# The second layer of the experts beside an LSTM: three units per slot early, instead of two and then one

## The diff under test

The list gives the number of expert units in each of the 32 slots of an iteration. The first layer stays in slots 0 to 9. The 20 units of the second layer move from slots 16 to 31 into slots 16 to 22. Their order is the same, and so are their operands, their banks and every wait. Counted from 0, the fourth units of the five experts (units 3, 7, 11, 15, 19) fall into slots 17, 19, 23, 27 and 31 before, and into slots 17, 18, 19, 21 and 22 after.

```diff
 BESIDE_LSTM = Experts([(layer, n) for layer in (W1, W2) for n in range(NET)],
-                      [2] * 10 + [0] * 6 + [2] * 4 + [1] * 12)
+                      [2] * 10 + [0] * 6 + [3] * 6 + [2] + [0] * 9)
```

## The program it belongs to

```python
x = x + attention(x, cond)          # 16 heads, a window of 3 tokens and one condition token
x = x + tanh_recurrence(x, cond)    # h = tanh(x_t @ Wx + h @ Wh + b), 256 steps
x = x + lstm(x, cond)               # 256 steps
# experts: 4 gated ones (512 hidden) and one shared, all of them computed for all tokens
for e in range(E):
    h = gelu(x @ ew1[e] + eb1[e])
    y = h @ ew2[e] + eb2[e]
    out = out + w_be[:, e] * mask[e] * y
x = x + out + gelu(x @ sw1 + sb1) @ sw2 + sb2
```

## Baseline

| what | value |
|---|---|
| median of 3 runs | 597.53 us (595.76 to 600.78) |
| the profiled execution: its own time, its span | 599.43 us, 597.6 us |
| TensorE matmul busy (PE) | 516.3 us, 86% |
| VectorE, ScalarE, GpSimd busy | 56%, 40%, 32% |
| mean granted TensorE clock | 0.643 |
| second-layer units into y_bank (L564) | 89.3 us in 280 records |
| chain that ended last | PE 56%, DVE 21%, ACT 10%, issue 7% |

### Profiler output for the unedited kernel

One profiled execution on the slowest core, in us unless ns is written; L12 is line 12 of the kernel. 1 busy time (PEld: TensorE's weight loads), 2 busy tenths in 40 slices (PEclk: granted clock), 3 DMA queues, 4 the chain that ended last, 5 costly groups with the idle time before them and its releaser, 6 DMA issues.

```text
span 597.6 us, 15682 instructions
## 1 busy us (share of the span) xinstructions
PE 516.3 (86%) x5315; PEld 400.7 (67%) x5315; DVE 333.2 (56%) x1728; ACT 238.0 (40%) x1312; POOL 189.7 (32%) x499
## 2 busy tenths in 40 slices
PE   6769699959997999799979999898979978987784
PEld 6246278447855896579657986687558866876574
DVE  1884236466657655665557555757566444444427
ACT  1101214232744265425543464336342733452244
POOL 0525654225342525251624242433334111100000
PEclk9955955555895559655975588557955555555557
DMA  7600000000000000000000000000000000000001
GB/s 240 203 9 0 1 1 2 1 1 4 1 2 1 3 2 2 3 2 0 0 0 0 0 0 0 0 1 2 2 1 3 2 1 2 3 1 2 1 0 37
DMA packets 8086, 8.00 MB, mean 13 GB/s; under 512 B 1751, under 2 KB 6492, under 8 KB 8028
## 3 DMA queue, kind: packets, MB, share of 16 engines
q1 hardware_dynamic: 8028, 7.26, 4.0%
HBM read 6.74 MB, written 0.52 MB: 12 GB/s over the span
## 4 chain that ended last, share of the span: by engine, by line
PE 56%; DVE 21%; ACT 10%; issue 7%; POOL 2%; DMA 2%; SPq 1%; ACTq 0%; DVEq 0%; POOLq 0%
PE gates_bank L521 8%; PE k_bank L489 7%; PE k_bank L466 6%; PE y_bank L564 5%; PE h_bank L552 5%; PE gates_bank L525 4%; DVE cell L1002 3%; DVE cell_prod L999 3%; ACT cell_bank L690 3%; PE y_bank L552 3%; PE k_bank L446 3%; DVE h_hi L1006 3%; PE gates_bank L505 3%; PE q_bank L484 2%; ACT cell L677 2%
## 5 line engine op out<-in xcount | busy, mean ns | idle before, releaser
L521 PEld LDWEIGHTS gates_bank<-h_hi,wl_parts 128*128 128x128 f16 x2040 | 86.7, 107 | 84.4 <-DVE h_hi L1006 79.9
L521 PE MATMUL gates_bank<-h_hi,wl_parts 128*128 128x4 f16 x2040 | 95.5, 169 | 40.7 <-DVE h_hi L1006 40.1
L765 POOL TENSOR_TENSOR r_lo<-r_full,r_hi 128x4 f16<-128x4 f32 x256 | 51.7, 202 | 222.9 <-ACT r_full L668 222.1
L999 DVE SCALAR_TENSOR_TENSOR cell_prod<-cell 128x8 f32<-128x8 f32 x256 | 48.5, 190 | 123.0 <-ACT cell L677 120.0
L677 ACT ACTIVATE cell<-gates_bank 128x16 f32<-128x16 f32 x256 | 47.0, 183 | 142.8 <-PE gates_bank L525 136.6
L564 PE MATMUL y_bank<-gel,fw_s 128*128 128x128 f32 x280 | 89.3, 440 | 0.2
L690 ACT ACTIVATE cell_bank<-cell 128x4 f32<-128x4 f32 x256 | 45.4, 177 | 90.5 <-DVE cell L1002 90.3
L1006 DVE SCALAR_TENSOR_TENSOR h_hi<-cell,cell_bank 128x4 f16<-128x4 f32 x256 | 40.4, 158 | 63.0 <-ACT cell_bank L690 63.0
L717 POOL TENSOR_TENSOR prod<-q_s,kd_s 128x384 f32<-128x384 f32 x64 | 64.0, 1003 | 25.9 <-ACT q_s L638 15.9
L564 PEld LDWEIGHTS y_bank<-gel,fw_s 128*128 128x128 f32 x280 | 66.7, 307 | 4.3 <-issue 3.3
L525 PE MATMUL gates_bank<-h_lo,wl_parts 128*128 128x4 f16 x1020 | 65.4, 169 | 0.0
(11 more groups left out here) (183 smaller groups left out, 926.7 us busy)
## 6 DMA issues: line engine op xcount, KB each, us to landing
fw_s<-in_fw SPq DMA_DIRECT2D x10, 256.0 KB
x_in<-in_xT SPq DMA_DIRECT2D x1, 512.0 KB, 3.6
wk_s<-in_wk SPq DMA_DIRECT2D x1, 512.0 KB, 4.3
wv_s<-in_wv SPq DMA_DIRECT2D x1, 512.0 KB, 5.5
wq_s<-in_wq SPq DMA_DIRECT2D x1, 512.0 KB, 5.7
spread_f<-in_spread SPq DMA_DIRECT2D x1, 512.0 KB
wo_s<-in_wo SPq DMA_DIRECT2D x1, 512.0 KB, 6.9
out_y<-acc SPq DMA_DIRECT2D x1, 448.0 KB, 3.2
```

What stands on the lines that cost most here:

```text
L521: pe.matmul(gates_ps[half][:, gate, col, :], wl_parts[:, part, gate * P:(gate + 1) * P], h_hi[:], start=False, stop=False, skip_group_chec ...
L999: dve.scalar_tensor_tensor(cell_prod[:], cell[:, 0:2, :], 1.0, cell[:, 3:5, :], ALU.add, ALU.mult).then_inc(cell_prod_ready, 1)
```

## Forecast, written ahead of the run

TensorE was taken as the chain in slots 23 to 31, with too little room where work arrives. Losses of 4.2 us less 2.7, in five iterations, plus about 4 in each of two, sum to 15, taken as 13: 610.5 us, range 600 to 621.

## On the chip

Change in run time: +2.8%.

The kernel with the new counts took 613.24 us (median of 4 runs, 613.12 to 620.31) against 597.66 us of the kernel before: a ratio of 1.0284, with a 95% interval of 1.0199 to 1.0369. It is slower: the whole interval lies above 1. The profiled execution took 613.18 us; its span of 611.4 us is 13.8 us longer than that of the profiled one of before.

The account below looks back on a forecast made before the run.

Parts of the forecast that it names:

- this wait and the gates behind it: Three expert boundaries inside slots: the next unit waits for ScalarE's eviction, the next step's gates behind it; 0.75 us in slot 17.
- Loss in iterations with attention: Slots 17 to 22, five iterations: overload and eviction waits together lose about 4.2 us each, before the gain of 2.7.
- Slot 17: Eviction ends at 307.29; two units at full clock and gates put the next tanh near 308.35, not 307.61: 0.75 us.
- Slot 18 (the eviction behind the exponent): Eviction comes behind the exponent, so the next gates start after eviction and unit: about 1.6 us.
- Slots 19 to 22: TensorE overfull by 0.25 us in slots 19, 20 and 21, 0.4 in slot 22; slot 21 about 1.0 more.
- Loss in the two iterations without attention: Iterations 6 and 7: nothing to gain, since a single unit already fits their slots; they lose about 4 us each.
- Gain in slots 23 to 31: Attention iterations: nine units leave, at most 3.9 us; some slots fall back on LSTM latency, so 2.7 us gained.
- The discount: Whole kernel: the 15 us sum taken as 13, as some stalls would hide behind VectorE's softmax work.
- The strongest way to the other side: From slot 17's end: fuller slots keep clock 1.00 longer, the third unit fits, about 590 us; faster by over 1%: 0.13.

## Looking back

### Why the prediction held, and where it missed

The main cause of the slower time is a wait. With three units per slot, three of the five experts now follow another one inside a slot, and TensorE holds the next expert's first unit until ScalarE has evicted the one PSUM bank that both use. The LSTM's next gate matmuls are queued behind that unit, so the recurrence waits too. TensorE's second-layer matmuls into that bank had 0.2 us of such idle time before and 24.2 us after. With the same counts and two banks in turn this wait was zero, and the kernel took 593.1 us instead of 613.2. In an iteration at half clock in all three kernels, slots 16 to 22 took 11.32 us before, 15.71 after and 12.33 with two banks: 3.38 us for the wait, 1.01 us for the load of three units. With the same 20 units in slots 16 to 22, but cut so that every change of expert falls between two slots (2, 2, 4, 4, 4, 2, 2), the kernel took 598.5 us.

- **The forecast**: 610.5 us, in a range of 600 to 621, slower by over 1%. Measured: 613.2 us, ratio 1.0284. The prediction named this wait and the gates behind it as the larger part of the loss, and that held.
- **Loss in iterations with attention**, forecast as 4.2 us each: slots 16 to 22 lost 20.69 us in five iterations, 4.14 each. That the two agree is partly luck. The forecast's own terms add up to 4.5 us (0.75 for slot 17, 1.6 for slot 18, 2.15 for slots 19 to 22), and two of them were off in opposite directions. Slot 17 was forecast on two units at full clock; it lost 0.65 us in the one iteration where the granted clock was 1.00 throughout, and 1.18 to 1.28 in the four where it was 0.71 to 0.72, 1.14 on average. Slot 18 (the eviction behind the exponent) lost 1.59 to 1.64. Slots 19 to 22 lost 1.4 us together on average: slot 21 1.0 us, slot 20 0.46 and slot 22 0.17, while slot 19, forecast as 0.25 longer, became 0.23 shorter. Before, VectorE's first LSTM operation in slot 19 took 0.72 us beside an addition of the softmax on GpSimd; after, that addition was over within the longer slot 18, and the operation took 0.17 us.
- **Loss in the two iterations without attention**, forecast as about 4 us each: 8.90 us together, 4.45 each.
- **Gain in slots 23 to 31**, forecast as 2.7 us per iteration: 2.04 (92.50 to 82.30 us in five). This term was mis-sized. I let these slots fall back as far as the LSTM's latency of 1.64 us, but without any unit the slots with a spread and a projection (0.43 and 0.72 us in the chain of waits) still took 1.67 to 2.17 us. The busy time by stretch shows it, slots 23 to 31 of iteration 3, before and then after:

```profile
317.92:336.50 18.58, 18.56 (x190) 15.46 (x188) 11.98 (x56) 5.79 (x39) 8.91 (x26) 0.50 0.00 0
```

```profile
322.43:338.82 16.39, 15.42 (x170) 11.65 (x170) 11.45 (x56) 4.51 (x38) 9.25 (x28) 0.50 0.00 0
```

TensorE's busy time fell by 3.14 us and the stretch by 2.19: the rest came back as idle time.

- **The discount** is a step that failed: the sum of 15 us was taken down to 13, since some stalls were to hide behind VectorE's softmax work, and no row gave its size. In the total no such relief shows. The changed slots, 16 to 31 of the seven iterations, lost 19.6 us in all (20.69 + 8.90 - 10.20 + 0.18), more than the undiscounted 15; slot 19 did gain as softmax work moved into the longer slot 18, but the other terms outweigh that. The profiled span grew by only 13.8 us because unchanged stretches were 5.8 us shorter in that execution, 2.73 of them by the clock in iteration 0. The medians differ by 15.6 us. So it is in part luck that the total came so close: the changed slots lost 6.6 us more than the 13 of the forecast, and stretches that it didn't count gave 5.8 back in the profiled execution.
- **The strongest way to the other side** was fuller slots keeping the full clock, for about 590 us. In the kernel as changed it didn't come: slots 16 to 22 had a granted clock of 0.58 in iteration 3 (0.62 before). With two banks in turn they had 0.86 there, and the kernel took 593.1 us. Why the clock stayed up there was not isolated.

### What to carry to other kernels

When filler work is moved into the gaps of a latency-bound loop, look first at where its own hand-overs fall: a unit that waits for another engine in the middle of a slot holds up everything queued behind it, the loop's next step included. Here two accumulation banks in turn made the same schedule 20 us faster than one bank did. And an engine's work may stand behind something long in its own order (a table load and an exponent), which must be added to the wait of whoever needs it.

### What the runs showed of the hardware that was not expected

The granted clock changed with no change of the work. Iteration 0 has no expert units, and its instructions are the same in both kernels, yet slots 11 to 14 took 9.58 us in one profile and 7.13 us in the other. Busy time of these slots, before and then after (the column behind POOL is the granted clock, 1.00 for 2.4 GHz, 0.50 for 1.2 GHz):

```profile
108.66:118.24 9.58, 9.58 (x80) 4.48 (x79) 3.01 (x20) 1.98 (x16) 1.79 (x5) 0.50 0.00 0
```

```profile
107.70:114.83 7.13, 7.13 (x80) 3.72 (x79) 3.00 (x20) 1.97 (x17) 1.79 (x5) 0.88 0.00 0
```

The profile with two banks in turn had 9.57 us here, the one with the units cut at whole experts 9.58, and the one with the eviction ahead of the exponent 7.07 us, at 0.89. Ahead of them TensorE was just as busy in either case (6.25 us of about 6.26 in slots 8 to 10). Two profiles of this kernel can therefore differ by some 2.5 us of clock that is not the change's. In slots 23 to 31 of iteration 3 of the kernel before, TensorE was busy for 18.56 of 18.58 us, and the granted clock was 0.50. What decides it was not isolated here.

VectorE's first operation on the LSTM's gates (L999, an add and a multiply) was held up where it ran beside GpSimd's first addition of the softmax's denominators (L732). In slot 19 of iteration 3 before:

```profile
310.48 0.72 DVE L999 SCALAR_TENSOR_TENSOR cell_prod<-cell 128x8 f32<-128x8 f32 x1 [1.57 <-ACT cell L677]
```

```profile
310.46 0.71 POOL L732 TENSOR_TENSOR half_den<-expd 16x256 f32<-16x256 f32 x1 [2.24 <-ACT expd L643]
```

In the kernel after, the addition was over by 312.54 and the operation, from 313.51, took 0.17 us. So it was in all five iterations with attention: 0.72 us before, 0.17 after. With two banks in turn and with the units cut at whole experts, where the operation began 0.33 us into the addition, it took 0.41 us. Each time that the two met, the operation ended 0.03 us after the addition's end; what holds it back was not isolated.
